# A two-layer decoder: idle products in the cross attention's fill, router logits inside the cross attention, a reshaped linear attention, early expert weights and token-ordered expert outputs

## What was changed

Cross attention: rounds that only make scores get two identity products; each sequence's second norm, its store, its turn and its router logits follow two turns later in the same stage.

```diff
                     last.then_inc(shifted, 1)
+                elif on(sb):
+                    idle_products(bp[:, 0, 0:P], 2)
...
+            def row_turn(b):
+                pe.wait_ge(x2_normed, b + 1)
+                pe.wait_ge(k_copied, min(2 * (b + 5), 2 * NB))
+                reused(pe, lg_set, b)
+                for c in range(2):
+                    last = pe.transpose(bk[:, c * S:(c + 1) * S], x2[:, b % 4, c * P:(c + 1) * P], g.ident[0:S, 0:S])
+                last.then_inc(x2_turned, 1)
+            def logits(b):
+                pe.wait_ge(x2_t, b + 1)
+                for c in range(2):
+                    last = pe.matmul(bk[0:S, 2 * P:2 * P + NE], x2T[:, c, :], g.wr[:, layer, c, :], start=(c == 0), stop=(c == 1))
+                last.then_inc(lg_made, 1)
...
-            for t in range(-3, NB + 1):
+            for t in range(-3, NB + 2):
```

```diff
+            def convolution(b):
+                for m in range(2):
+                    for n in range(TAPS):
+                        last = pe.matmul(bc[0:S, m * P:(m + 1) * P], vT[:, m, n:n + S], taps[:, m, n, :],
+                                         start=(n == 0), stop=(n == TAPS - 1))
...
+            def divide(b):
+                dve.tensor_scalar(inv[:, :, :], num[:, :, P:P + HM], float(S), None, ALU.add).then_inc(inverted, 1)
...
+                dve.tensor_tensor(inv[:, :, :], inv[:, :, :], num[:, :, P + HM:VW], ALU.add).then_inc(inverted, 1)
...
+                dve.reciprocal(inv[:, :, :], inv[:, :, :]).then_inc(inverted, 1)
...
-                    dve.reciprocal(rows(den[:, :, :]), rows(den[:, :, :])).then_inc(inverted, 1)
...
-                    for n in range(1, TAPS):
-                        for m in range(2):
-                            dve.scalar_tensor_tensor(conv[:, m, :], vT[:, m, bass.ds(b, 1), n:n + S], g.lepe[:, m, n:n + 1],
-                                                     conv[:, m, :], ALU.mult, ALU.add).then_inc(conved, 1)
```

```diff
-            for b in range(NB):
-                body(b, 0)
             pe.wait_ge(chosen, 1)
...
+            fetch(0)
+            pool.wait_ge(ew.second_found, 1)
+            pool.tensor_copy(ew.rows[:, 1:2], ew.second[:, :]).then_inc(ew.row_set, 1)
+            pool.wait_ge(ew.row_set, 2)
+            fetch(1)
...
-            for b in range(NB):
-                link(dve.tensor_tensor(cum[:, b + 1, :], cum[:, b, :], tot[:, b, :], ALU.add))
+            for n in range(4):
+                old, new, d = sums[n % 2], sums[1 - n % 2], 1 << n
+                link(dve.tensor_tensor(new[:, NB // 2:, :], old[:, NB // 2:, :], old[:, NB // 2 - d:NB // 2 + NB - d, :], ALU.add))
```

```diff
+                pool.indirect_dma_start(y_dram, bass.IndirectOffsetOnAxis(ap=to[:, slot, :], axis=0), y[:, slot % 2, :], None) \
+                    .then_inc(stored[slot % 2], 16)
...
-                sp.dma_start(y_dram[bass.ds(m * SLOTS, SLOTS), :], y[:, u % 2, :]).then_inc(stored[u % 2], 16)
...
-                for k in range(top):
-                    pool.indirect_dma_start(yg[:, b, k, :], None, y_dram,
-                                            bass.IndirectOffsetOnAxis(ap=g.yrow[:, k, b:b + 1], axis=0)).then_inc(y_in[b], 16)
...
+            for n in range(4):
+                for k in range(top):
+                    rows = y_dram[(1 + k * NB + 4 * n) * S:(5 + k * NB + 4 * n) * S]
+                    sp.dma_start(yg[:, 4 * n:4 * n + 4, k, :], rows.rearrange("(b t) d -> t b d", t=S)).then_inc(y_in[n], 16)
```

More of the change, by code:

```diff
@@ L52 @@
 QUADS = H // 4
+NW = 4
 def expert_tiles(top):
@@ L151, in persistent @@
     g.yrow = sb("yrow", [S, 2, NB], I32)
+    g.lg = sb("lg", [S, NB, NE])
+    MT, most = NT // SLOTS, expert_tiles(2)
+    g.em8 = sb("em8", [S, NB, NE])
+    g.thr = sb("thr", [P, NE, MT])
+    g.tm = sb("tm", [P, most])
+    g.part = sb("part", [P, 1])
+    g.place = sb("place", [S, SLOTS])
+    g.seq = sb("seq", [S, NB])
+    g.before = sb("before", [S, S])
     g.loads = Phase(nc, "loads")
     g.x_in = g.loads.sem("x0", "x1", "x2", "x3")
-    g.line_in, g.cross_in, g.rest_in = g.loads.sem("line", "cross", "rest")
+    g.line_in, g.cross_in, g.rest_in, g.counts = g.loads.sem("line", "cross", "rest", "counts")
     return g
@@ L637, in spread_nm, with store_row @@
                         .then_inc(nm_spread[b % RB], 16)
-            for t in range(-2, NB):
+            def store_row(b):
+                sp.wait_ge(x2_normed, b + 1)
+                sp.dma_start(xn_dram[b * S:(b + 1) * S, :], x2[:, b % 4, :]).then_inc(x2_stored[b % 4], 16)
+            for t in range(-2, NB + 2):
                 if on(t + 2):
@@ L646, in _ @@
                     spread_k(t + 2, 1)
+                if on(t - 2):
+                    store_row(t - 2)
+            for u in range(4):
+                sp.wait_ge(x2_stored[u], 16 * (NB // 4))
         @block.tensor
@@ L757, in out_product @@
                 for c in range(2):
-                    last = pe.matmul(bm[0:S, 0:D], aoT[:, c, :], g.wo_x[:, layer, c, :], start=(c == 0), stop=(c == 1))
+                    last = pe.matmul(bm[0:S, 0:D], aoT[:, 1 - c, :], g.wo_x[:, layer, 1 - c, :], start=(c == 0), stop=(c == 1))
                 last.then_inc(out_made, 1)
@@ L769, in _ @@
             last = NB - 1
-            for t in range(-3, NB + 1):
+            pe.matmul(bk[0:S, 0:NE], g.ones[0:1, 0:S], g.br[0:1, layer, :], start=True, stop=True).then_inc(br_made, 1)
+            for t in range(-3, NB + 2):
                 round_of(t, 0)
@@ L829, in _ @@
                     out_product(t - 1)
+                if on(t - 2):
+                    logits(t - 2)
         @block.scalar
@@ L960, in _ @@
                 dve.tensor_copy(g.crow[:, 1, :], bm[0:S, 0:D]).then_inc(crow_set, 1)
-            for t in range(-3, NB + 1):
+            dve.wait_ge(br_made, 1)
+            dve.tensor_copy(brb[:, :], bk[0:S, 0:NE]).then_inc(br_set, 1)
+            for t in range(-3, NB + 3):
                 for slot in range(8):
@@ L1024, in linear_attention @@
[L1024 to L1029, removed]
+    qk = ph.sb("qk", [S, 2, 2 * D])
+    v = ph.sb("v", [S, 2, 2, VW])
+    gate = ph.sb("gate", [S, 3, D])
+    qT = ph.sb("qT", [P, 2, S])
@@ L1092, in _, with x_turn, queries_keys @@
-            steps(pe, T, 3, 4, 1, body)
+            def x_turn(b):
+                pe.wait_ge(x_normed, b + 1)
+                reused(pe, o_t, b - 2)
+                for c in range(2):
+                    last = pe.transpose(ba[:, c * S:(c + 1) * S], xn[:, b % 2, :].rearrange("t (p c) -> t c p", c=2)[:, c, :], g.ident[0:S, 0:S])
+                last.then_inc(x_turned, 1)
+            def queries_keys(b):
+                pe.wait_ge(x_t, b + 1)
+                reused(pe, roped, 3 * b)
+                for c in range(2):
+                    last = pe.matmul(bqk[0:S, :], xT[:, 1 - c, :], g.w_l1[:, 1 - c, 0:2, :].rearrange("p r n -> p (r n)"),
+                                     start=(c == 0), stop=(c == 1))
+                last.then_inc(qk_made, 1)
@@ new lines, in values_gates, with keys_values @@
+            def values_gates(b):
+                reused(pe, v_copied, b)
+                reused(pe, g_copied, b)
+                for c in range(2):
+                    last = pe.matmul(bvg[0:S, :], xT[:, c, :], g.w_l1[:, c, 2:4, :].rearrange("p r n -> p (r n)"),
+                                     start=(c == 0), stop=(c == 1))
+                last.then_inc(vg_made, 1)
+            def keys_values(b):
+                pe.wait_ge(qk_done, b + 1)
+                pe.wait_ge(v_copied, b + 1)
+                if b == 0:
+                    pe.wait_ge(set_v, 2)
+                reused(pe, kv_masked, b)
+                for m in range(2):
+                    last = pe.matmul(bkv[:, m * VW:(m + 1) * VW], qk[:, b % 2, D + m * P:D + (m + 1) * P], v[:, b % 2, m, :],
+                                     start=True, stop=True)
+                last.then_inc(kv_made, 1)
@@ new lines, in q_turn, with v_turn @@
+            def q_turn(b):
+                pe.wait_ge(vT_copied, b + 1)
+                for m in range(2):
+                    last = pe.transpose(bt[:, m * S:(m + 1) * S], qk[:, b % 2, m * P:(m + 1) * P], g.ident[0:S, 0:S])
+                last.then_inc(q_turned, 1)
+            def v_turn(b):
+                pe.wait_ge(v_copied, b + 1)
+                reused(pe, q_t, b)
+                for m in range(2):
+                    last = pe.transpose(bt[:, (2 + m) * S:(3 + m) * S], v[:, b % 2, m, 0:P], g.ident[0:S, 0:S])
+                last.then_inc(v_turned, 1)
@@ new lines, in convolution, with numerators @@
+            def convolution(b):
+                pe.wait_ge(vT_copied, b + 1)
+                reused(pe, conv_added, b)
+                for m in range(2):
+                    for n in range(TAPS):
+                        last = pe.matmul(bc[0:S, m * P:(m + 1) * P], vT[:, m, n:n + S], taps[:, m, n, :],
+                                         start=(n == 0), stop=(n == TAPS - 1))
```

(159 more changed lines are left out.)

547 lines of the change are left out of this document (262 added, 285 removed).

## The computation

```python
# layer 0                                   # layer 1
x += line_attention(norm(x))                x += mala_attn(norm(x))      # linear attention
x += cross_attention(norm(x), ctx)          x += cross_attention(norm(x), ctx)
x += top2_of_8_experts(norm(x))             x += top1_of_8_experts(norm(x))

def mala_attn(q, k, v):                     # q, k rotated; 8 heads of 32
    num = q @ (k^T v) * scale + vsum
    den = q @ (sum of k) * scale + S
    return (num / den + lepe_conv(v)) * gate    # 5 taps, then @ Wo
```

## Where the time went without the edit

| | us |
|---|---|
| median of three runs | 1753.49 (1752.35 to 1757.32) |
| the profiled execution's own time | 1737.61 |
| its span | 1735.5 |
| TensorE busy | 1419.8 (82%) |
| VectorE busy | 754.8 (43%) |
| ScalarE busy | 540.6 (31%) |
| GpSimd busy | 414.6 (24%) |
| mean granted TensorE clock | 0.864 |

### One profiled run, no edit

One profiled execution on the slowest core, in us unless ns is written; L12 is line 12 of the kernel. 1 busy time (PEld: TensorE's weight loads), 2 busy tenths in 40 slices (PEclk: granted clock), 3 DMA queues, 4 the chain that ended last, 5 costly groups with the idle time before them and its releaser, 6 DMA issues. The chain is left out here.

```text
span 1735.5 us, 35382 instructions
## 1 busy us (share of the span) xinstructions
PE 1419.8 (82%) x13764; PEld 1099.0 (63%) x13764; DVE 754.8 (43%) x1813; ACT 540.6 (31%) x1222; POOL 414.6 (24%) x502
## 2 busy tenths in 40 slices
PE   5887689999987499999807666658999998759996
PEld 2555456677765499999605555535776766549994
DVE  4555345555522422222345666644555652132224
ACT  2655134555531122222102111102555553112220
POOL 5665200000001344444351111120000000124443
PEclk8999779999995699999858888756999997659997
DMA  6000011111101499999410000001111110139993
GB/s 205 2 2 2 13 28 29 31 33 33 31 6 43 164 328 325 329 322 329 143 56 1 0 0 0 0 13 24 33 35 29 36 28 6 43 128 336 325 323 118
DMA packets 62474, 170.45 MB, mean 98 GB/s; under 512 B 18715, under 2 KB 43659, under 8 KB 48012
## 3 DMA queue, kind: packets, MB, share of 16 engines
q0 software_dynamic: 21120, 130.53, 21.1%
q1 hardware_dynamic: 41228, 38.14, 8.0%
HBM read 139.37 MB, written 12.85 MB: 88 GB/s over the span
## 5 line engine op out<-in xcount | busy, mean ns | idle before, releaser
L912 DVE TENSOR_REDUCE xa_mx<-xa_ps_s 112x2 f32<-112x750 f32 x256 | 241.0, 941 | 245.5 <-PE xa_ps_s L657 242.1
L663 PEld LDWEIGHTS xa_ps_p<-xa_qT,xa_kT 32*125 32x125 f32 x3072 | 197.0, 188 | 112.9 <-ACT xa_p L836 78.7
L663 PE MATMUL xa_ps_p<-xa_qT,xa_kT 32*125 32x112 f32 x3072 | 239.6, 287 | 31.9 <-DVE xa_mx L912 11.1
L836 ACT ACTIVATE xa_p<-xa_ps_p 125x672 f32<-125x672 f32 x256 | 187.0, 730 | 239.6 <-PE xa_ps_p L663 239.6
L657 PE MATMUL xa_ps_s<-xa_kT,xa_qT 32*112 32x375 f32 x1024 | 244.3, 555 | 11.5 <-DVE xa_mx L912 7.7
L1516 PEld LDWEIGHTS ex_ps_h<-ex_xT,ex_w 128*128 128x128 f32 x1792 | 213.3, 195 | 10.4 <-DMA ex_w<-in_experts0a,ex_now 3.9
L1516 PE MATMUL ex_ps_h<-ex_xT,ex_w 128*128 128x128 f32 x1792 | 213.9, 279 | 6.8 <-DMA ex_w<-in_experts0a,ex_now 3.5
L1527 PE MATMUL ex_ps_y<-ex_w,ex_hT 128*128 128x256 f32 x896 | 202.7, 379 | 0.0
L1527 PEld LDWEIGHTS ex_ps_y<-ex_w,ex_hT 128*128 128x128 f32 x896 | 165.9, 190 | 20.2
L1550 ACT ACTIVATE ex_hT<-ex_ps_h,ex_w 128x128 f32<-128x128 f32 x224 | 70.0, 363 | 274.9 <-PE ex_ps_h L1516 268.7
L1562 DVE TENSOR_SCALAR ex_hT<-ex_ps_h,ex_w 128x128 f32<-128x128 f32 x224 | 68.3, 347 | 173.3 <-PE ex_ps_h L1516 172.1
(11 more groups left out here) (271 smaller groups left out, 2224.2 us busy)
## 6 DMA issues: line engine op xcount, KB each, us to landing
xa_kT<-xa_kU SPq DMA_DIRECT2D x128, 93.8 KB
ys<-ex_y SPq DMA_DIRECT2D x56, 128.0 KB
xa_qT<-xa_qU SPq DMA_DIRECT2D x64, 56.0 KB
xn<-rt_xn SPq DMA_DIRECT2D x8, 448.0 KB
cT<-in_ctxT SPq DMA_DIRECT2D x4, 750.0 KB, 8.3
xa_qT<-xa_nmT SPq DMA_DIRECT2D x128, 1.8 KB
x<-in_x SPq DMA_DIRECT2D x4, 448.0 KB, 5.6
out_x<-x SPq DMA_DIRECT2D x16, 112.0 KB
```

The lines of the kernel that those rows point to most:

```text
L663: return pe.matmul(bp[0:CT, i, c * S:(c + 1) * S], kT[r:r + 32, b % RB, n, c * CT:(c + 1) * CT], qT[r:r + 32, b % RB, n, :], start=True, s ...
L836: act.activation(p[slot % 4][:, :, :], bp[0:CT, :, 0:NC3 * S], ACT.Exp).then_inc(exped, 1)
L912: dve.tensor_reduce(mx[:, b % 2, j:j + 2, n], bsc[0:S, :, 0:CL], AX, ALU.max).then_inc(maxed, 1)
```

## On the chip

Change in run time: -10.5%.

The changed kernel takes 1570.74 us, median of four runs (1563.44 to 1578.71), against 1755.4 us before, the median of four runs too: a ratio of 0.8948, 95% interval 0.89 to 0.8996, 184.7 us less.

What follows compares the result with a forecast made beforehand. Stages are separated by barriers, so each one's loss was taken to lie on the path, one after another. Gains of 46 + 4 + 8 + 16 + 55 + 26 + 8 = 163 us gave 1590 us, range 1555 to 1640.

Steps and rivals of the forecast that it cites:

- the linear attention: Linear attention stage: TensorE and VectorE wait for each other; turn from over 14 to 10.5 us, stage 243 to 188, gain 55 us.
- the router: Route and cross attention, both layers: 39 us leaves each route, 11 us plus 5 us tail returns; net gain 46 us.
- the running sums: Route stage, both layers: running sums made by doubling give 2 us a layer, 4 us.
- The identity products in the fill: Cross attention fill: the products keep TensorE's clock up while only scores are made; 4 us a layer, 8 us.
- The experts: Experts stages: two tiles' weights fetched early shorten the start; 8 us a layer, 16 us.
- The combine: Combine stages: plain loads replace the pace of GpSimd's gathers, VectorE then sets it; gain 26 us in layer 0, 8 in layer 1.
- The way to a slower kernel: Lower TensorE clock in cross attention, scatters delaying weight fetches: ends at 1765 us; chance of slower by over 0.3% 0.02.

## Afterwards

### Why the prediction was right in its total, and where its steps missed

The forecast was 1590 us, by a sum of 163 us. Measured were 1570.7 us, 184.7 us less by the medians and 173.8 us less by the two profiled spans, which the steps below are read against.

The main cause of the gain is the order of work in the linear attention. The forecast said that its two busy engines wait for each other, that a turn would fall from over 14 us to 10.5 and the ends of the stage would take 20 us: 188 us in all, a gain of 55 us. This step was right in kind and is the term that was most mis-sized: the turn fell to 9.57 us and the ends to 11.5 us, the stage from 243.4 to 164.6 us, 79 us. With the old linear attention alone put back the kernel took 1658.8 us. With exactly its old instructions, and only VectorE's order changed, it took 1576.3 us. In that order the addition of the last result stands at the end of the turn and the norm of the next sequence ahead of the mask, so that TensorE's next turn waits behind neither. The stage fell from 243.9 to 172.9 us, so 71 of the 79 us can be had by the order alone.

The forecast's 10.5 us a turn stood close to the 10 us for which TensorE was busy in an old turn (123 of 175 us). But part of that busy time was the lower level of the clock. In the kernel before TensorE stood 3.7 us a turn on average for that norm, and the clock granted over the inner turns was 0.84 of the upper level of 2.4 GHz. The product of 512 columns at the head of a turn took 2.41 us in the turn read; with the wait gone the grant is 1.00 and it takes 1.88 us. In the two runs with the old instructions, as many of them kept TensorE busy for 126.9 us in the old order and for 106.1 us in the new one. The reordering removed the wait and the slow time behind it.

The Trainium skill, "TensorE: Matmul & The Clock Gate", section "What's actually happening", says that "the default state is throttled, and activity releases the throttle". These numbers agree.

What looks like the heart of the new linear attention is the convolution made by TensorE and the reciprocal of 8 numbers per row in place of 224 per partition. It took some 4 us of VectorE work from each turn and was worth little. With about that much VectorE work added again, on scratch buffers, the kernel took 1579.3 us, 8.5 us more with overlapping intervals, and the inner turn stayed at 9.6 us. The new turn is TensorE's (111 of 120 us busy), the reordered old one VectorE's (111 of 120 us).

The second cause is the router. The forecast was that 39 us would leave each route stage and 16 us come back in each cross attention, a net of 46 us, with 4 us more for the running sums. With the router alone put back the kernel took 1621.1 us, 50.4 us more; its four stages, cut in the profile, give a net of 38 us. The route stages lost 40.1 and 40.9 us, of which 0.8 and 1.7 us are the chain's own, 2.5 us where 4 was forecast. In the cross attention the moved work costs 0.86 us a turn where 0.7 was forecast. This step held in kind and roughly in size, but it had no term for the head of the stage: in layer 1 the first norm now waits 5.7 us in VectorE's queue behind the copy of the router's bias, and the first maximum comes 5.4 us later than without the router. That part is a matter of order too; no run moved the copy.

The identity products in the fill, which stand first in the change's name, were forecast at 8 us in all, a figure given without a row behind it. This term was too small by half. Without them the two fills are 15.9 us longer and the kernel took 1593.5 us, 22.7 us more: the granted clock over the fill of layer 0 is 0.53 without them and 1.00 with them. They and the router's cost in the cross attention offset each other, so that the two cross attentions together are only 9.9 us longer than before.

The experts were forecast at 8 us a layer, from a shorter start in a stage where "both limits lie close together". That step failed. Its window of 305 us, with a mean of 280 GB/s, held 7 us of the route before, the stage's start and 33 us of the next stage. Cut at the stage's own ends, TensorE was busy for 251.8 of 252.3 us behind the start, so weights that come earlier can only shorten the start: from 13.0 to 9.7 us in layer 0 and from 12.6 to 10.9 us in layer 1. In layer 0 TensorE waited 3.5 us for the first weights before, and that wait is gone. The two stages together won 3.7 us.

The combine was forecast at 26 and 8 us and gave 19.7 and -0.7. VectorE sets the pace of layer 0 as forecast, 22 us from its first to its last operation, but the stage's head grew. Between the experts' last copy and the first VectorE operation of combine lie 13.0 us in layer 0 and 14.7 us in layer 1, against 7.3 and 6.1 before. The timeline of the kernel after in layer 1:

```profile
1532.16 0.99 POOL L1675 DMA_INDIRECT ys<-ex_y,ex_to  x1
1542.21 2.06 SPq L1869 DMA_DIRECT2D cb_yg<-ys  x4
...
1546.49 0.87 DVE L1836 SCALAR_TENSOR_TENSOR cb_yg<-cb_yg,wtop,cb_ps_b 112x256 f32<-112x256 f32 x2 [14.73 <-DMA cb_yg<-ys]
```

From the issue of the last scatter to the first load lie 10.1 us here and 6.6 us in layer 0, and the first load, of four sequences, is waited for until 4.3 us after its issue began. The forecast had no term for either. How the 10.1 us divide between the scatter's landing and the barrier was not tried. For the experts and the combine no run puts the old code back; their figures are the stages of the two profiles.

The way to a slower kernel that the forecast named was a lower clock through most of the cross attention and weights held up behind the scatters. It did not come: the grant over cross attention 0 is 0.96, and TensorE's experts are as busy as before.

Against the stages, the linear attention was forecast 24 us too small and the router, sums and fill together 13 us too small; experts and combine were forecast 12 and 15 us too large. That these nearly cancel is luck, and so is part of how close the total came, 11 us from the difference of the spans and 19 us from the median.

### What to carry to other kernels

Where two engines alternate in a turn and neither is full, look at what each engine's first instruction of the turn waits for before taking any work away: an in-order queue that puts the consumer of the last result ahead of the producer of the next input makes a loop through both. Moving two blocks within the turn gave 71 us here, while some 4 us less work a turn gave under 9. TensorE, waiting inside that loop, also paid in clock (0.84 against 1.00), so its busy time in the trace was no lower bound. Cut windows at the stage's own first and last instruction before calling a stage bound by transfers, and where a stage with few products must run at its pace, a cheap product that needs nothing can be worth its time.

### What the hardware showed that was not expected

- Adding TensorE work shortened TensorE's busy time. Over the fill of layer 0 it was busy for 27.04 us with 82 matmul instructions at a granted clock of 0.53, and for 21.12 us with 126 at 1.00.
- VectorE operations took longer beside GpSimd ones. In the new linear attention the gate's product of 112x256, two operands from SBUF, takes 1.27 us while GpSimd's sum runs, where an addition of the same size with one operand from PSUM takes 0.41 us just before it. VectorE's addition to x in the combine, 112x256 with both operands from SBUF, takes 0.42 us on average in layer 1, where GpSimd adds nothing, and 0.60 us in layer 0, where it does. The rows of the linear attention:

```profile
928.42 0.41 DVE L1329 TENSOR_TENSOR lin_o<-lin_o,lin_ps_c 112x256 f32<-112x256 f32 x1
...
928.58 1.27 POOL L1378 TENSOR_TENSOR lin_qk<-lin_t 112x512 f32<-112x512 f32 x1 [2.57 <-DVE lin_t L1303]
928.86 1.27 DVE L1335 TENSOR_TENSOR lin_og<-lin_o,lin_gate 112x256 f32<-112x256 f32 x1
```

The Trainium skill, "GPSIMD Engine Reference", section "Specifications", states that GpSimd shares its SBUF interfaces with VectorE and contends with VectorE instructions that have two SBUF inputs. These rows agree; no run took the GpSimd sum away.
